# Reordered set-up and earlier hand-over of blocks 8 to 10 in a fused attention and expert layer

## Chip, cores and metric

The kernel runs on one core of one Trainium2 chip. The metric is device time in microseconds, from launch to the end of the core's work. The kernel is written by hand for each engine: SP (SyncE) only issues transfers, GpSimd (POOL), ScalarE (ACT), VectorE (DVE) and TensorE (PE) each have an instruction list of their own, and semaphores order them. An engine works through its list in order, so a wait holds back everything that is written behind it.

## What is computed

Input x has 2 batches of 4096 rows of 256 numbers. Layer 0 has two halves, each with a residual:

```
x = x + LN(attn(LN(x)))
x = x + LN(ffn(LN(x)))
attn: x = LN(x)*w+b; qk = silu(x Wqk' + bqk); v = silu(x Wv' + bv)
      four heads = rope(qk*gamma + beta): quad_q, lin_q, quad_k, lin_k
      in groups of 64: relu(quad_q quad_k'/64 + bias)^2 v
      over the batch:  lin_q (sum lin_k' v / n)
      out = silu(x Wg' + bg) * (both) ; out Wo' + bo ; LN
ffn:  gate over 32 experts, best 4 in the best 4 of 8 groups, capacity 1280;
      per expert silu(x w1) * (x w3) @ w2, plus a shared expert
```

The bias of the 64-row groups comes from 65 position numbers and is laid out as a Toeplitz matrix through a buffer in DRAM.

## The kernel before, in words

The 8192 rows are 16 blocks of 512 (g = 0 to 15, NB = 8 to a batch). `attention` (line 256) calls, on each engine, the same sequence of stage functions: `first_a`, then `step_a(0..7)` (queries, heads, values, local scores, the sum of lin_k' v in one PSUM bank), `last_a`, then `step_b(0..7)` (gate, blend with the finished sum, output projection, norms, routing, each with its own lag in blocks up to LAG = 4). The second batch starts while the first drains: `step_both(8..11)` does step_a of blocks 8 to 11 and the lagging norms and routing of blocks 4 to 7; `step_a(12..15)`, `step_b(8..15)`, `step_tail` and the expert phase (about 980 to 1753 us) follow.

A block's x goes this way: SP loads it into the one buffer xa (`next_x`, line 315, waits until the last block was normalised); VectorE's `x_stats` takes mean and variance; ScalarE's `sqrt_x` the root; VectorE's `x_scale` its inverse; GpSimd's `normalise` (L506) writes xn; TensorE's `turn_x` (L1476) transposes it; ScalarE's `x_out` copies it to xt; `queries` (L1484, L1486), `silu_u`, GpSimd's `heads` (L516, L521: gamma and beta), VectorE's `rotate` (L1050 to L1056: rope) and TensorE's `turn_heads` (L1506) follow. In step_both, `turn_xf` (L1646) transposes the rows that ScalarE's `norm_3` wrote (row, L765) for the router; `logits` (L1656) waits for the slot numbers of the block before (`slots`, dsti, L1240); `count` (L1680 on) waits for the chosen experts (hit, L1195). GpSimd's `scatter` (L495) sends rows to their expert's slots, 16 indirect transfers a block in two halves; `weigh_rows` (L544) multiplies by ln2_w ahead of `add_bias` and `stats_2`.

Set-up (lines 290 to 311, 636 to 647, 956 to 1009, 1448 to 1459): SP issues nine loads and ScalarE nine, on one semaphore for each engine (s_load, s_loada; the positions have s_pos). VectorE waits for all of them before the first scaling of weights by ln1_w:

```
            dve.wait_ge(s_load, 16 * 8)
            dve.wait_ge(s_loada, 16 * 9)
```

TensorE then makes the products of the raw weights with ln1_b (gate bias in bank 1, query bias in bank 0, value bias in bank 2), VectorE adds them to the biases, the value and output biases are split into a high and a low part (vbh, vbl), and `meet` (line 246) makes all five engines wait for each other. Only then does SP issue `load_x(xa, 0, ld_x)`.

Where the second batch comes in, x of block 8 is loaded in step_b(5), its statistics are in step_b(5), root and scale in step_b(6) and normalise(8) in step_b(6) behind weigh_rows; block 9 follows in step_b(6) and (7), block 10 at the end of step_b(7) and in step_both(8). xn is one buffer.

Of the kernel before, what the change touches and what calls it, by code (L numbers as in the profile page):

```python
# [4 lines left out]
P = 128  # L5
# [3 lines left out]
def build_program(nc, x, wqk_t, wv_t, wg_t, wo_t, ln1_w, ln1_b, bqk, bg, bv, bo, ln2_w, ln2_b,  # L9
# [47 lines left out]
    with ctx:  # L57
# [27 lines left out]
        xn = sb("xn", [P, TB, D], F32, c1)  # L85
# [160 lines left out]
        def meet(eng, name):  # L246

            eng.drain().then_inc(ph[name], 1)
            for other in ph:
                if other != name:  # L250
                    eng.wait_ge(ph[other], 1)
# [37 lines left out]
        def _(sp):  # L289
            sp.dma_start(pe_row[:, :], pos_emb.partition_broadcast(G64)).then_inc(s_pos, 16)  # L290
            for dst_, src in (
                (l1w[:, :], ln1_w), (l1b[:, :], ln1_b),
                (wraw[:, 0], wv_t.rearrange("(k p) n -> p k n", p=P)),
                (wraw[:, 1], wg_t.rearrange("(k p) n -> p k n", p=P)),
                (gbi[:, :], bg), (vb[:, :], bv.partition_broadcast(P)), (ob[:, :], bo.partition_broadcast(P)),
                (cst[:, :], consts),
            ):
                sp.dma_start(dst_, src).then_inc(s_load, 16)

            sp.wait_ge(s_ext, 5)  # L300
            W = 2 * G64 - 1
            sp.dma_start(toep_d[0:G64 * W].rearrange("(a c) -> a c", c=W), ext[:, 0:W]).then_inc(s_toep, 16)
            sp.wait_ge(s_toep, 16)
            src = toep_d[G64 - 1:G64 - 1 + G64 * (W - 1)].rearrange("(a c) -> a c", c=W - 1)[:, 0:G64]
            for q in range(2):
                sp.dma_start(toep[q * G64:(q + 1) * G64, q * G64:(q + 1) * G64], src).then_inc(s_tl, 16)
            meet(sp, "sp")

            def rows_at(t, g):
                return t[g * BLK:(g + 1) * BLK, :].rearrange("(t p) d -> p t d", p=P)  # L310

# [75 lines left out]
            def step_b(g, m, on):  # L387
# [3 lines left out]
                if g == NB - 3:  # L391
                    load_x(xa, NB, ld_x)
# [93 lines left out]
        def _(pool):  # L486
            meet(pool, "pool")

# [10 lines left out]
            def normalise(g):  # L499

                pool.wait_ge(d_rs, g + 1)
                if g % NB > 0:

                    pool.wait_ge(p_x, g * KD)
                for t in range(TB):
                    ins = nc.gpsimd.tensor_scalar(xn[:, t, :], xa[:, t, :], rs_a[:, t:t + 1], nm_a[:, t:t + 1],  # L506
                                                  ALU.mult, ALU.add)
# [126 lines left out]
        def _(act):  # L634
            for dst_, src in (
                (qraw[:, :, :], wqk_t.rearrange("(k p) n -> p k n", p=P)), (qb[:, :], bqk.partition_broadcast(P)),
                (wr[:, :, :], route_t.rearrange("(k p) n -> p k n", p=P)),
                (wo[:, :, :], wo_t.rearrange("(k p) n -> p k n", p=P)),
                (gam[:, :], gamma.partition_broadcast(P)), (bet[:, :], beta.partition_broadcast(P)),
                (cos[:, :, :], rope[0]), (sin[:, :, :], rope[1]), (tok_id[:, :], token_ids),  # L640
            ):
                act.dma_start(dst_, src).then_inc(s_loada, 16)

            act.wait_ge(s_dve, 13)
            nc.scalar.activation(vbh[:, :], vb[:, :], ACT.Copy).then_inc(s_act, 1)
            nc.scalar.activation(obh[:, :], ob[:, :], ACT.Copy).then_inc(s_act, 1)
            meet(act, "act")
# [181 lines left out]
            def step_b(g, m, on):  # L829
# [31 lines left out]
                if g == NB - 1:  # L861
                    sqrt_x(NB + 2)
# [92 lines left out]
        def _(dve):  # L955
            own = Own(dve, s_dve, 0)
            own.step(nc.vector.memset(eps[:, 0:1], EPS))
            own.step(nc.vector.memset(eps[:, 1:2], EPS * EPS))
            own.step(nc.vector.memset(hit_all[:, :], 0.0))
            own.step(nc.vector.memset(ones_b[:, :], 1.0))  # L960
            own.step(nc.vector.memset(ones_r[:, :].bitcast(F32), 1.0))
            own.step(nc.vector.memset(qb_f[:, :], 0.0))

            for z in (vb_r, ob_r, kvd, kvl, lq):
                nc.vector.memset(z[:, :].bitcast(F32), 0.0)

            dve.wait_ge(s_pos, 16)
            M, R = G64 - 1, MAXREL
            edge = pe_row[:, R:R + 1]
            nc.vector.tensor_copy(ext[:, 0:M - R], edge.to_broadcast([G64, M - R])).then_inc(s_ext, 1)  # L970
            nc.vector.tensor_copy(ext[:, M:M + R + 1], pe_row[:, 0:R + 1]).then_inc(s_ext, 1)
            nc.vector.tensor_copy(ext[:, M + R + 1:2 * G64], edge.to_broadcast([G64, 2 * G64 - M - R - 1])).then_inc(s_ext, 1)
            nc.vector.tensor_copy(ext[:, M - R:M], pe_row[:, R:0:-1]).then_inc(s_ext, 1)
            nc.vector.memset(toep[:, :], 0.0).then_inc(s_ext, 1)
            dve.wait_ge(s_load, 16 * 8)
            dve.wait_ge(s_loada, 16 * 9)

# [865 lines left out]
```

## Time and profile before

| | |
|---|---|
| runs (3), median | 1830.49 us (1827.22 to 1833.2) |
| the profiled execution, its own time | 1828.98 us |
| its span, first to last instruction | 1827.2 us |
| TensorE busy | 1608.8 us, 88% |
| VectorE, ScalarE, GpSimd busy | 54%, 50%, 53% |
| mean granted TensorE clock | 0.95 |
| scatter, L495 | 256 times, 1016 ns in the mean |

Times inside a row are us from the start of the span. In timeline rows the columns are start, busy time of the row's instructions, engine, line, operation, what is written and read, how many; in brackets the idle time of the engine just before and what ended it. SPq is SP's queue of transfers; its rows are issues, not transfers. Granted clock is a share of 2.4 GHz: 1.00 is that level and 0.50 is 1.2 GHz; what lies between is a mean over a stretch with both.

### The profile page before, as it was taken

The page shows a single profiled execution, that of the slowest core. Times are in us where ns is not written, and L with a number is a line of the kernel's source. Part 1 is how long each engine was busy: PE and PEld are TensorE (multiplying, and loading weights), DVE is VectorE, ACT ScalarE, POOL GpSimd, SP SyncE. Part 2 cuts the span into 40 slices and gives each one's busy share as a digit, 9 for nine tenths or more (in the row PEclk, how much of TensorE's full clock was granted, in tenths as well). Part 3 has the DMA queues.
Part 4 walks back from the last instruction along what each step waited for, and adds up shares of the span by engine and source line. Part 5 has one row for each costly group of instructions (what it writes and reads, how often), then busy time and mean ns, then how long its engine had stood idle before and what let it go on. Part 6 is the DMA issues. An engine that isn't in the chain of part 4 may idle for free.

```text
span 1827.2 us, 30332 instructions
## 1 busy us (share of the span) xinstructions
PE 1608.8 (88%) x11005; PEld 1392.9 (76%) x11005; DVE 992.7 (54%) x3036; ACT 916.1 (50%) x1693; POOL 961.4 (53%) x730
## 2 busy tenths in 40 slices
PE   3799999957699999768998999999999999999930
PEld 2555677754465777668998999999999999999930
DVE  3454146866573148676653555555555555555547
ACT  1343246643532356465654555555555555555545
POOL 0533012764468314743452777777777777676630
PEclk9999999977899999989998999999999999999975
DMA  3232324533445434535445576786777767667567
GB/s 118 81 139 92 144 93 166 201 130 113 160 151 189 157 126 146 182 116 171 137 145 191 156 158 148 172 191 139 162 162 185 174 153 174 161 153 155 121 149 249
DMA packets 176373, 279.14 MB, mean 153 GB/s; under 512 B 38460, under 2 KB 123880, under 8 KB 170590
## 3 DMA queue, kind: packets, MB, share of 16 engines
q1 hardware_dynamic: 107088, 193.91, 32.4%
q0 software_dynamic: 63168, 73.94, 19.2%
q10 hardware_dynamic: 5968, 9.34, 1.8%
q8 instruction: 89, 1.46, 0.3%
q14 instruction: 60, 0.48, 0.1%
HBM read 144.47 MB, written 186.52 MB: 181 GB/s over the span
## 4 chain that ended last, share of the span: by engine, by line
PE 78%; DVE 9%; ACT 6%; DMA 3%; POOL 2%; issue 2%; SPq 0%; POOLq 0%; ACTq 0%; DVEq 0%
PE bank L1467 14%; PE bank L1465 14%; PE bank L1466 14%; PE bank L1516 6%; PE bank L1619 5%; PE bank L1669 5%; PE bank L1551 4%; PE bank L1495 3%; PE bank L1637 3%; ACT yt L949 2%; PE bank L1486 2%; PE bank L1656 1%; DMA xa<-in_x 1%; DVE x2r L1429 1%; DVE st L1014 1%
## 5 line engine op out<-in xcount | busy, mean ns | idle before, releaser
L618 POOL DMA_INDIRECT y_d<-eo,sx x320 | 503.4, 1573 | 238.8 <-ACT eo L919 125.2
L1465 PE MATMUL bank<-eh,wh 128*128 128x256 f32 x1536 | 452.7, 295 | 0.0
L1467 PE MATMUL bank<-eh,wl 128*128 128x256 f32 x1536 | 436.9, 284 | 0.0
L1466 PE MATMUL bank<-el,wh 128*128 128x256 f32 x1536 | 436.8, 284 | 0.0
L495 POOL DMA_INDIRECT xe_d<-row,dsti x256 | 260.1, 1016 | 138.6 <-issue 75.5
L1465 PEld LDWEIGHTS bank<-eh,wh 128*128 128x128 f32 x1536 | 297.3, 194 | 0.0
L1466 PEld LDWEIGHTS bank<-el,wh 128*128 128x128 f32 x1536 | 297.2, 194 | 0.0
L1467 PEld LDWEIGHTS bank<-eh,wl 128*128 128x128 f32 x1536 | 296.4, 193 | 0.0
L1127 DVE TENSOR_TENSOR hf<-bank,sa 128x512 f32<-128x512 f32 x192 | 132.2, 688 | 187.4 <-ACT sa L722 187.4
L722 ACT ACTIVATE sa<-bank 128x512 f32<-128x512 f32 x192 | 114.7, 597 | 226.7 <-PE bank L1467 226.6
L1465 PE MATMUL bank<-wh,hh 128*128 128x256 f32 x768 | 218.1, 284 | 1.4 <-DVE hl L1132 1.4
L1467 PE MATMUL bank<-wh,hl 128*128 128x256 f32 x768 | 217.9, 284 | 0.0
L1466 PE MATMUL bank<-wl,hh 128*128 128x256 f32 x768 | 217.9, 284 | 0.0
L1132 DVE TENSOR_TENSOR hl<-hf,hh 128x512 fp32r<-128x512 f32 x192 | 132.9, 692 | 134.0 <-ACT hh L727 134.0
L727 ACT ACTIVATE hh<-hf 128x512 fp32r<-128x512 f32 x192 | 121.4, 632 | 165.4 <-DVE hf L1127 165.4
L1122 DVE TENSOR_TENSOR el<-bank,eh 128x512 fp32r<-128x512 f32 x192 | 132.2, 689 | 94.0 <-ACT eh L717 93.8
L544 POOL TENSOR_TENSOR yb<-yb,w2b 128x1024 f32<-128x1024 f32 x16 | 37.8, 2361 | 247.5 <-ACT yb L765 247.4
L1465 PEld LDWEIGHTS bank<-wh,hh 128*128 128x128 f32 x768 | 148.0, 193 | 1.6 <-DVE hl L1132 1.6
L1466 PEld LDWEIGHTS bank<-wl,hh 128*128 128x128 f32 x768 | 148.0, 193 | 0.0
L1467 PEld LDWEIGHTS bank<-wh,hl 128*128 128x128 f32 x768 | 148.0, 193 | 0.0
L919 ACT ACTIVATE eo<-bank,sx 128x256 f32<-128x256 f32 x320 | 131.6, 462 | 1.8 <-PE bank L1467 1.8
L1619 PE MATMUL bank<-xt,wg 128*128 128x512 f32 x256 | 121.5, 608 | 8.5 <-ACT gsb L760 8.2
(200 smaller groups left out, 2883.3 us busy)
## 6 DMA issues: line engine op xcount, KB each, us to landing
xg<-xe_d SPq DMA_DIRECT2D x160, 289.0 KB, 3.1
wld<-in_w SPq DMA_DIRECT2D x96, 256.0 KB
vt_d<-vt SPq DMA_DIRECT2D x16, 1024.0 KB, 4.0
vt<-vt_d SPq DMA_DIRECT2D x16, 1024.0 KB, 7.5
xa<-in_x SPq DMA_DIRECT2D x16, 512.0 KB, 4.0
xt_d<-xt SPq DMA_DIRECT2D x16, 512.0 KB, 3.2
xt<-xt_d SPq DMA_DIRECT2D x16, 512.0 KB, 5.9
xb<-in_x SPq DMA_DIRECT2D x16, 512.0 KB, 5.3
```

The source lines that it names most:

```text
L495: pool.indirect_dma_start(xe_d, bass.IndirectOffsetOnAxis(ap=dsti[q][:, j:j + 1], axis=0), rowb[q][:, j // TOPK, :], None, bounds_check=NS ...
L618: pool.indirect_dma_start(y_d, bass.IndirectOffsetOnAxis(ap=sx[buf][:, t, 0:1], axis=0), eo[buf][:, t, :], None, bounds_check=NT - 1, oob_ ...
L722: nc.scalar.activation(sa[q][:, :, :], bank[bk][:, :].rearrange("p (k n) -> p k n", k=KD), ACT.Silu) \
L727: nc.scalar.activation(hh[q][:, :, :], hf[q][:, :, :], ACT.Copy).then_inc(a_hh, 1)
L919: ins = nc.scalar.activation(eo[buf][:, t, :], bank[6 + c % 2][:, t * D:(t + 1) * D], ACT.Copy, scale=sx[buf][:, t, 1:2].bitcast(F32))
L1122: nc.vector.tensor_tensor(el[q][:, :, :], bank[bk][:, :].rearrange("p (k n) -> p k n", k=KD), eh[q][:, :, :].bitcast(F32), ALU.subtract).t ...
L1127: nc.vector.tensor_tensor(hf[q][:, :, :], bank[bk][:, :].rearrange("p (k n) -> p k n", k=KD), sa[q][:, :, :], ALU.mult).then_inc(d_hf, 1)
L1132: nc.vector.tensor_tensor(hl[q][:, :, :], hf[q][:, :, :], hh[q][:, :, :].bitcast(F32), ALU.subtract) \
L1465: nc.tensor.matmul(dst_, ah, bh, start=start, stop=False, **kw)
L1466: nc.tensor.matmul(dst_, ah, bl, start=False, stop=False, **kw)
L1467: return nc.tensor.matmul(dst_, al, bh, start=False, stop=stop, **kw)
L1619: ins = nc.tensor.matmul(bank[c % 2][:, :], wg[:, k, c * P:(c + 1) * P], xt[g % 2][:, k, :], start=(k == 0), stop=(k == KD - 1))
```

## The change

1. **Set-up.** `meet` goes. Every load has a semaphore of its group (s_lq query weights and ln1, s_lc constants, s_lh gamma and beta, s_lr rope, s_lv value, s_lg gate and output bias, s_lo output and router weights and token numbers). SP's order is ln1_b, x(0), ln1_w, constants, positions, value weights, value bias, gate weights, gate bias, output bias; ScalarE keeps six loads ahead and issues three after its first root. The work of VectorE's and TensorE's set-up moves into `first_a`, between the stages of blocks 0 to 2. The memsets of kvd and lq go, the gate bias product is made in bank 7.
2. **Blocks 8 to 10.** Loads, statistics, root, scale and normalise of these blocks move one step_b earlier. xn becomes two buffers. In step_b(7) GpSimd does heads(8) ahead of weigh_rows(6) and takes the second half of scatter(2), which leaves step_b(6).
3. **step_both.** ScalarE does roots, scales and norm_3 ahead of query_high, VectorE does scales ahead of q_and_k, GpSimd does its half scatter ahead of weigh_rows.

```diff
 SP set-up and first_a
+            for dst_, src, done in (
+                (l1b[:, :], ln1_b, s_lq), (xa[:, :, :], rows_at(x, 0), ld_x), (l1w[:, :], ln1_w, s_lq),
+                (cst[:, :], consts, s_lc), (pe_row[:, :], pos_emb.partition_broadcast(G64), s_pos),
+                (wraw[:, 0], ..., s_lv), (vb[:, :], ..., s_lv),
+                (wraw[:, 1], ..., s_lg), (gbi[:, :], bg, s_lg), (ob[:, :], ..., s_lg),
+            ):
+                sp.dma_start(dst_, src).then_inc(done, 16)
             def first_a(b):
-                load_x(xa, 0, ld_x)
+                bias_out()
                 next_x(1)
+                bias_in()
                 store_xt(0)
                 next_x(2)
 SP step_b
-                if g == NB - 3:
+                if g == NB - 4:
                     load_x(xa, NB, ld_x)
...
+                if g == NB - 3:
+                    next_x(NB + 1)
                 if g == NB - 2:
-                    next_x(NB + 1)
+                    next_x(NB + 2)
                 if g == NB - 1:
                     store_xt(NB)
-                    next_x(NB + 2)
 GpSimd
-                if g % NB > 0:
-                    pool.wait_ge(p_x, g * KD)
+                if g % NB > 1:
+                    pool.wait_ge(p_x, (g - 1) * KD)
             def step_b(g, m, on):
+                if g == NB - 1:
+                    heads(NB)
                 if on[1]:
                     weigh_rows(g - 1)
+                if g == NB - 3:
+                    normalise(NB)
                 if g == NB - 2:
-                    normalise(NB)
+                    normalise(NB + 1)
                 if g == NB - 1:
-                    heads(NB)
-                    normalise(NB + 1)
+                    scatter(NB - 6, 1)
                 if on[4] and g != NB - 1:
                     scatter(g - 4, 0)
+                if on[4] and g != NB - 1 and g != NB - 2:
                     scatter(g - 4, 1)
             def step_both(g, m, on):
                 normalise(g + 2)
                 heads(g + 1)
+                scatter(3 + m // 2, m % 2)
                 if on[1]:
                     weigh_rows(g - 1)
-                scatter(3 + m // 2, m % 2)
 ScalarE step_both
                 x_out(g + 1, 5)
                 turn(g - 4, 0)
+                if on[3]:
+                    roots(g, on)
+                    scales(0, g)
+                    norm_3(g - 3)
                 query_high(g, m)
                 silu_u(g + 1, 5)
                 for t in range(TB):
                     values(g, t)
                 expo(g - 4)
-                if on[3]:
-                    roots(g, on)
                 sqrt_x(g + 3)
-                if on[3]:
-                    scales(0, g)
-                    norm_3(g - 3)
 VectorE first_a, without the small operations
+                (memsets; s_lq) bmat, wq
                 x_stats(0)
+                (s_pos) ext, toep
                 x_scale(0)
+                (s_pe 1) qb, qb_f; (s_lv) wv
                 x_stats(1)
+                memsets
                 x_scale(1)
+                (s_lg) wg; (s_lc) tri
                 x_stats(2)
+                (s_pe 2) vb
                 x_scale(2)
+                (s_act 1) vbl, vb_r, vb_r; (s_lr)
                 rotate(0)
+                (s_pe 3) gb; (s_act 2) obl, ob_r, ob_r; (s_tl) bias_s; (s_lo)
 VectorE step_b: x_stats(8), (9), (10) in steps 4, 6, 7; x_scale in 5, 6, 7
 VectorE step_both
+                if on[3]:
+                    scales(0, g)
                 q_and_k(g)
                 q_low(g)
                 less_max(g - 4, routing, 2, 0)
                 groups(g - 4, routing)
-                if on[3]:
-                    scales(0, g)
 TensorE
             def first_a(b):
+                query_bias()
+                pe.wait_ge(s_lc, 16)
                 turn_x(0, 5)
+                pe.wait_ge(s_dve, SET["q"])
                 queries(0, 5)
+                value_bias()
+                gate_bias()
```

## Rows read from the trace of the kernel before

**Rows 1.** Timeline of the set-up, 0 to 75 us, all engines

```profile
1.36 0.57 SPq L298 DMA_DIRECT2D l1w<-in_ln_w  x1
...
14.98 0.36 DVE L979 COPY bmat<-l1b 128x128 f32<-128x128 f32 x2 [7.08 <-DMA cst<-in_consts]
...
19.72 3.73 PE L1458 MATMUL bank<-wraw,bmat 128*128 128x512 f32 x4
...
25.24 0.69 DVE L996 TENSOR_TENSOR vbl<-vb,vbh 128x512 fp32r<-128x512 f32 x1 [0.74 <-ACT obh L646]
...
28.55 10.85 SPq L313 DMA_DIRECT2D xa<-in_x  x2
...
32.70 1.40 DVE L1014 BATCH_NORM_STATS2 st_a<-xa 128x6 f32<-128x256 f32 x4 [4.28 <-DMA xa<-in_x]
...
52.16 1.41 DVE L1014 BATCH_NORM_STATS2 st_a<-xa 128x6 f32<-128x256 f32 x4 [6.29 <-DMA xa<-in_x]
...
58.95 1.97 PE L1506 MATMUL bank<-cst,hr 128*128 128x128 f32 x8 [8.79 <-DVE hr L1056]
```

**Rows 2.** Windows by step: stretch, length; PE, PEld, DVE, ACT, POOL busy; clock; DMA

```profile
382.20:398.90 16.70, 0.00 (x1) 0.03 (x1) 6.41 (x12) 6.48 (x12) 13.06 (x9) 0.54 0.38 121
398.90:424.40 25.50, 23.76 (x93) 17.83 (x93) 13.31 (x69) 7.27 (x13) 7.77 (x6) 0.70 0.18 63
424.40:462.10 37.70, 26.83 (x116) 16.91 (x115) 24.15 (x99) 16.10 (x29) 22.35 (x20) 0.73 0.42 142
462.10:492.20 30.10, 22.75 (x115) 14.15 (x115) 20.27 (x89) 13.93 (x25) 14.44 (x14) 0.83 0.40 143
492.20:522.60 30.40, 23.05 (x115) 14.23 (x114) 22.92 (x94) 12.21 (x21) 15.04 (x14) 0.83 0.35 126
541.00:558.00 17.00, 17.00 (x77) 9.87 (x76) 6.93 (x13) 6.00 (x11) 14.75 (x14) 1.00 0.41 152
```

**Rows 3.** TensorE's waits, 300 to 545 us: total, times, longest

```profile
PE bank L1646 <- ACT row L765: 19.2, 3, 6.4
...
PE bank L1656 <- DVE dsti L1240: 3.5, 1, 3.5
```

**Rows 4.** Timeline, 377 to 552 us, around step_both

```profile
386.38 1.08 ACT L809 ACTIVATE yo<-bank 128x512 f32<-128x512 f32 x2
...
386.49 2.34 POOL L544 TENSOR_TENSOR yb<-yb,w2b 128x1024 f32<-128x1024 f32 x1 [3.01 <-ACT yb L765]
...
393.53 5.12 POOL L506 TENSOR_SCALAR xn<-xa,rs_a,nm_a 128x256 f32<-128x256 f32 x4
...
427.27 0.23 DVE L1024 RECIPROCAL rs_b<-sd_b 128x12 f32<-128x12 f32 x1 [10.84 <-ACT sd_b L775]
...
499.70 1.94 PE L1646 MATMUL bank<-cst,row 128*128 128x128 f32 x8 [6.41 <-ACT row L765]
...
503.06 5.27 PE L1495 MATMUL bank<-vt,hr 128*64 128x512 f32 x8
...
523.66 3.65 PE L1495 MATMUL bank<-vt,hr 128*64 128x512 f32 x8
```

**Rows 5.** Transfers issued in 0 to 75 us: size each, median us to landing

```profile
xa<-in_x SPq DMA_DIRECT2D x4, 512.0 KB, 4.1
...
wraw<-in_wv_t SPq DMA_DIRECT2D x1, 512.0 KB, 6.1
```

**Rows 6.** Timeline of step_b(5) to step_b(7)

```profile
333.54 2.37 POOL L544 TENSOR_TENSOR yb<-yb,w2b 128x1024 f32<-128x1024 f32 x1 [1.61 <-ACT yb L765]
...
339.94 0.69 DVE L1151 TENSOR_TENSOR og<-bank,gsb 128x512 f32<-128x512 f32 x1 [0.92 <-PE bank L1637]
...
345.56 0.39 PE L1667 MATMUL bank<-ob_r,ones_r 128*128 128x256 f32 x1 [0.78 <-DVE og L1151]
...
364.54 0.98 POOL L495 DMA_INDIRECT xe_d<-row,dsti  x1 [0.30 <-issue]
...
366.31 1.41 DVE L1014 BATCH_NORM_STATS2 st_a<-xa 128x6 f32<-128x256 f32 x4 [2.97 <-DMA xa<-in_x]
```

More of the change, by code:

```diff
@@ L244, in wait @@
                 self.eng.wait_ge(self.s, self.base + self.n)
[L246 to L251, printed above, removed]
+        SET = {"eps": 2, "bmat": 9, "q": 12, "vb": 19, "v": 22, "gb": 23}
         LAG = 4
@@ L955, in _ @@
         def _(dve):
[L956 to L965, printed above, removed]
@@ L1005, in _ @@
-            dve.wait_ge(s_tl, 32)
-            own.wait()
-            own.step(nc.vector.tensor_tensor(bias_s[:, :], toep[:, :], off_block, ALU.add))
-            meet(dve, "dve")
             def stats(own_, src, st, mv, tiles, done):
@@ new lines, in first_a @@
+                dve.wait_ge(s_lq, 64)
+                for k in range(KD):
+                    own.step(nc.vector.tensor_copy(bmat[:, k, :], l1b[:, k:k + 1].to_broadcast([P, P])))
+                assert own.n == SET["bmat"]
+                for k in range(KD):
+                    ins = nc.vector.tensor_scalar(wq[:, k, :], qraw[:, k, :], l1w[:, k:k + 1], None, ALU.mult)
+                own.step(ins)
+                x_stats(0)
+                dve.wait_ge(s_pos, 16)
+                M, R = G64 - 1, MAXREL
@@ new lines, in first_a @@
+                x_scale(0)
+                dve.wait_ge(s_pe, 1)
+                own.step(nc.vector.tensor_tensor(qb[:, :], bank[0][:, 0:QK], qb[:, :], ALU.add))
+                own.wait()
+                own.step(nc.vector.tensor_copy(qb_f[0:1, :], qb[0:1, :]))
+                assert own.n == SET["q"]
+                dve.wait_ge(s_lv, 32)
+                for k in range(KD):
+                    ins = nc.vector.tensor_scalar(wv[:, k, :], wraw[:, 0, k, :], l1w[:, k:k + 1], None, ALU.mult)
@@ L1090, in first_a @@
+                own.step(ins)
                 x_stats(1)
+                own.step(nc.vector.memset(hit_all[:, :], 0.0))
+                own.step(nc.vector.memset(ones_b[:, :], 1.0))
+                own.step(nc.vector.memset(hit_was[:, :], 0.0))
                 x_scale(1)
+                dve.wait_ge(s_lg, 48)
+                for k in range(KD):
+                    ins = nc.vector.tensor_scalar(wg[:, k, :], wraw[:, 1, k, :], l1w[:, k:k + 1], None, ALU.mult)
+                own.step(ins)
@@ L1092, in first_a @@
+                dve.wait_ge(s_lc, 16)
+                own.step(nc.vector.tensor_copy(tri[:, :], cst[:, P:2 * P]))
                 x_stats(2)
+                dve.wait_ge(s_pe, 2)
+                own.step(nc.vector.tensor_tensor(vb[:, :], bank[2][:, :], vb[:, :], ALU.add))
+                assert own.n == SET["vb"]
                 x_scale(2)
-                rotate(0)
+                dve.wait_ge(s_act, 1)
+                own.wait()
+                own.step(nc.vector.tensor_tensor(vbl[:, :], vb[:, :], vbh[:, :].bitcast(F32), ALU.subtract))
@@ new lines, in first_a @@
+                own.wait()
+                own.step(nc.vector.tensor_copy(vb_r[0:1, :], vbh[0:1, :].bitcast(F32)))
+                own.step(nc.vector.tensor_copy(vb_r[32:33, :], vbl[32:33, :].bitcast(F32)))
+                assert own.n == SET["v"]
+                dve.wait_ge(s_lr, 32)
+                rotate(0)
+                dve.wait_ge(s_pe, 3)
+                own.step(nc.vector.tensor_tensor(gb[:, :], bank[7][:, 0:KH], gbi[:, :], ALU.add))
+                assert own.n == SET["gb"]
+                dve.wait_ge(s_act, 2)
@@ new lines, in first_a @@
+                own.step(nc.vector.tensor_tensor(obl[:, :], ob[:, :], obh[:, :].bitcast(F32), ALU.subtract))
+                own.step(nc.vector.tensor_copy(ob_r[0:1, :], obh[0:1, :].bitcast(F32)))
+                own.wait()
+                own.step(nc.vector.tensor_copy(ob_r[32:33, :], obl[32:33, :].bitcast(F32)))
+                dve.wait_ge(s_tl, 32)
+                own.step(nc.vector.tensor_tensor(bias_s[:, :], toep[:, :], off_block, ALU.add))
+                dve.wait_ge(s_lo, 48)
+                own.wait()
```

167 lines of the change are left out of this document (77 added, 90 removed).

## The prediction

> **What bounds the kernel now.** I read the profile table first: TensorE is busy 88% of the span, so only the stretches where it is not busy can be shortened by reordering. The slices show two near the change: the first 60 us and 380 to 525 us. In the second the granted clock falls too, so idle time there costs twice.
>
> The timeline of the set-up [rows 1] shows a barrier in effect. The first derived tile, bmat, runs only at 14.98, when the last of 17 loads lands; x for block 0 is issued at 28.55, after every engine has met; its statistics start at 32.70 and the first transposed heads reach TensorE at 58.95. The reader should see that the row at 58.95 waits on VectorE's rotation, that on statistics of the third x block (52.16), that on a load. Weights are not in that chain.
>
> For 380 to 525 I took the windows by TensorE's steps [rows 2], then its waits [rows 3]. Between step_b(7) and step_both(8) it does nothing for 16.7 us, clock 0.54, waiting for xn of block 9. After that three steps each lose 6.4 us waiting for ScalarE's normalised row, and 3.5 us go once to the slot numbers. Clocks are 0.70 to 0.83 there, while step_a at 541 is busy 17.00 of 17.00 us at 1.00. Eight transpositions take 1.94 just after such a wait, and add_kv 5.27, against 3.65 at full clock [rows 4].
>
> **Set-up, from VectorE's statistics of x(0) to turn_heads(0).** Before: 32.70 to 58.95, 26.25 us [rows 1]: three x loads, each behind GpSimd's normalise of the last. That chain stays. What changes is its start and what is put into it.
>
> Start. x is SP's second load; the second issue starts at 1.36 [rows 1]. One x load alone lands 4.1 us after its issue, a weight of the same 512 KB with both queues full after 6.1 [rows 5]. That gives 5.4 to 7.4; I take 6.8, since ScalarE's queue has 0.35 MB of small loads beside it from the start. The Trainium skill (DMA: Bandwidth & Descriptors, "Issuing engines are not separate DMA queues") says that loads of different issuers share the same 16 DMA engines and interleave. By that the second row is the one that holds here and "x first" is first on one queue only; by the lone row the end would come 1.4 us sooner. VectorE waits for l1w just behind x, then makes bmat (0.36 [rows 1]) and wq (about as long): statistics at 7.8. Worst bound: x lands as late as the last load, 14.9, the start of bmat; best: 6.3.
>
> What is added in the chain: the value bias now stands between x_scale(2) and rotate(0): ScalarE's copy, vbl (0.69 [rows 1]) and two copies of single rows, 2.0 us with the handovers. So turn_heads(0) comes at 7.8 + 26.25 + 2.0 = 36.05, **22.9 us sooner** (15.8 to 24.4 by the bounds).
>
> Costed at nothing: the five ext operations lie under ScalarE's root; wv and wg scalings and the memsets under loads of x(1) and x(2), which VectorE waits 6.3 us for [rows 1]; dropped memsets were under weight loads already. The value products (3.73 [rows 1]) and gate products follow queries(0), while TensorE would otherwise wait for the rotation; without that cover they would cost 7. gb, the output bias rows and bias_s follow rotate(0), while TensorE turns heads for 1.97; some 0.3 us may show. New VectorE waits (s_lv, s_lg, s_lc, s_lr, s_tl, s_lo) have queued behind them the statistics of x(1) and x(2), but their loads were issued by 11 us, against need at 18 or later. SP's bias_out and bias_in stand ahead of next_x(1), next_x(2) and store_xt(0) and wait for less than these. ScalarE's three late loads (1.5 us of issuing) lie under the first normalise.
>
> **Blocks 8 to 10, steps b4 to b7.** x_stats(8), about 1.8 us, moves to b4 and leaves b5: nothing on balance. In b6 x_stats(9) stands before gated(2). Its load follows normalise(8), which follows weigh_rows(4) on GpSimd (from 333.54): load issued about 338, landed 342, statistics done 344; gated(2), which waits behind them now, was over by 340.6 [rows 6]. What is left of the delay after stats_2, which lies before gated(3), is 2.2 us: TensorE's output product of b6, at 345.56 after a wait of 0.78 for VectorE [rows 6], comes **2.2 later**. b7 had this stall already (2.97 for x at 366.31 [rows 6]) and keeps it. On SP, next_x(9) now stands before load_v(7), which moves by some 5 us and had most of a step in hand: covered. Scatter(1) on GpSimd starts 2 us later and still ends before b6's weigh_rows is ready.
>
> **Start of step_both(8).** Before: weigh_rows(6) at 386.49, heads(8), normalise(9) at 393.53 for 5.12, TensorE at 398.90 [rows 4, 2]. After: xn(9) is ready since about 364; TensorE waits only for ScalarE's copy of block 7's output rows, 387.5 [rows 4] + 2.2 = 389.6. Gain 9.3 net of the stall. heads(8) runs before weigh_rows(6): rotate(8) ends near 393.4. Scatter(2,1), eight times 1.28 (0.98 and 0.30 before it [rows 6]), is moved past both, to 391.7 to 401.9; normalise(10) behind it is over by 404 to 407 and turn_x(10) wants it at 414.
>
> **Steps 8 to 11.** ScalarE does the root and norm_3 before query_high, silu_u and values instead of after, VectorE's scales before q_and_k. VectorE had idled 10.84 us for that root [rows 4]. Step by step, from the windows:
> Step 8, 25.5: starts as cold as before and now holds the root and norm_3; TensorE has transposes, queries and logits to do meanwhile, and only values from the third tile on need ScalarE. I take 24.7.
> Step 9, 37.7: minus 6.4 for the row, minus 1.8 for work no longer done cold, plus 2.3: weigh_rows(7) now stands behind scatter(3,0) (10 us), add_bias(7), stats, slots(4) wait for it and the wait of 3.5 for the slot numbers grows to 5.8. 31.8.
> Step 10, 30.1: minus 6.4, minus 2.3 of cold turning and add_kv (at most half of 1.94, and 5.27 less 3.65 [rows 4]). 21.4.
> Step 11, 30.4: minus 6.4, minus 3.1 cold, plus 2.4: what is late next is the hit mask behind rotate(11). 23.3.
> Sum 101.2 against 123.7: **22.5 us**. Bounds: nothing, if the root is as late as before; 35, if no wait is left and all is at full clock. VectorE's busy time in steps 9 to 11, 24.2, 20.3 and 22.9 [rows 2], is a floor; 21.4 and 23.3 stand just above it. From step 12 on TensorE is busy all the time [rows 2], so an earlier start there should pass through to the end.
>
> **Sum.** 22.9 + 9.3 + 22.5 = 54.7. Against the profiled execution, 1828.98: 1774.3. It is 1.5 below the median of the runs, so for a median **1776**.
>
> **Rivals.**
> - *The row wait becomes a root wait.* VectorE's scales come after add_bias, three statistics and slots; if these are as late as ScalarE's values were, the three 6.4 us return under another name. For: VectorE is busy 24.15 of 37.7 us in step 9 and gets the new weigh_rows wait. Against: its 10.84 us idle. Gain 22.9 + 9.3: 1798.
> - *The clock stays up.* I charge cold work for most of step 8 and the logits and values of step 9; without it 13 us less: 1763. For: the hole before step 8 shrinks from 16.7 to 5.3. Against: in the 30 us steps 6.4 of waiting was enough for a mean of 0.83.
> - *x is not really first.* If the load is shared so that x lands with the weights (14.9), set-up gives 15.8: 1783.
> - *Slower: TensorE does not come up to 2.4 GHz after the new, piecemeal start.* Between 8 and 36 us it now gets bias products, transposes and queries in scraps, then step_a. A step_a is 17 us of unbroken TensorE work at 1.00 [rows 2]; at the 1.2 GHz level that is 17 more. It decides from the fourth such step (4 x 17 = 68 against 54.7); five cold steps give 1861. Against: after a hole with a mean of 0.54 step 8 itself had 0.70 [rows 2].
>
> **Chances.** Forecast 0.60 (1768 to 1786 with its own bounds), root wait 0.16, clock up 0.12, x late 0.07, slower 0.03, and 0.02 that losses meet the gains within 0.3% (5.5 us, about what measuring this kernel can tell from none). Range 1761 to 1799 takes in the first four. Faster 0.95, same 0.02, slower 0.03.
>
> **What would show it.** Right: x_stats(0) near 8, turn_heads(0) near 36, weights still landing after; TensorE's wait before step_both(8) near 5 and on ScalarE's yo; no wait on row in steps 9 to 11, but one on dsti in step 9 and on hit in step 11; a load wait before x_stats(9). Wrong: x landing past 10; rs_b still waiting 10 us on sd_b; x_stats(9) holding b6 by more than 4 us; steps 12 to 15 longer than 17.5, which would mean that GpSimd's scatters give the gain back.

## The result, and the profile after

The changed kernel takes **1783.01 us** (median of 4 runs, 1781.31 to 1787.51), the kernel before 1828.86 on the same chip (4 runs, 1826.07 to 1833.20). The ratio is 0.975 (95% interval 0.972 to 0.978): 46 us less. The forecast was 1776, the range 1761 to 1799; the gain came out 9 us smaller than the 54.7 forecast.

The head of the page of the profile after, and two of its lines of 40 slices:

```profile
span 1780.9 us, 30317 instructions
...
PE 1601.2 (90%) x11005; PEld 1390.0 (78%) x11005; DVE 997.1 (56%) x3034; ACT 915.3 (51%) x1692; POOL 965.7 (54%) x730
...
PE   4999999877999998688998999999999999999920
...
PEclk8999999978999999799999999999999999999965
```

TensorE does the same work in a span that is 46.3 us shorter (1827.2 to 1780.9). The two weak stretches of the slices have both shrunk. The windows by TensorE's steps, to be laid beside [rows 2]; the first is the hole ahead of step 8, then steps 8 to 12 (columns as there):

```profile
365.50:370.78 5.28, 0.00 (x1) 0.01 (x1) 1.52 (x1) 5.16 (x11) 5.07 (x2) 0.58 0.14 50
370.78:397.90 27.12, 24.26 (x92) 18.72 (x93) 23.50 (x84) 11.06 (x18) 20.27 (x18) 0.64 0.39 132
397.90:432.02 34.12, 23.59 (x115) 15.47 (x115) 26.69 (x106) 16.17 (x29) 21.72 (x17) 0.80 0.44 149
432.02:455.87 23.85, 22.07 (x116) 14.13 (x115) 20.40 (x86) 14.10 (x25) 16.04 (x14) 0.93 0.52 180
455.87:476.99 21.12, 20.35 (x115) 13.12 (x114) 17.73 (x79) 9.76 (x16) 18.31 (x16) 1.00 0.53 188
476.99:494.52 17.53, 17.53 (x91) 10.40 (x90) 13.26 (x56) 8.80 (x14) 15.02 (x15) 1.00 0.49 181
```

The hole went from 16.7 to 5.3 us, steps 8 to 11 from 123.7 to 106.2, the clock of steps 10 and 11 from 0.83 to 0.93 and 1.00. TensorE's waits from 0 to 545 us, beside [rows 3]:

```profile
PE bank L1534 <- DVE hr L1005: 12.1, 2, 9.3
PE bank L1691 <- DVE dsti L1255: 10.8, 2, 9.0
PE bank L1702 <- DVE og L1166: 10.3, 8, 5.2
...
PE bank L1502 <- ACT yo L814: 5.3, 1, 5.3
PE bank L1715 <- DVE hit L1210: 3.8, 3, 1.6
```

The wait for ScalarE's row, 19.2 us in all, is gone. What stands there now is the wait for dsti (9.0 in step 9), and a new one of 5.2 for og, VectorE's gated products, in block 6. The timeline of the set-up, beside [rows 1]:

```profile
1.17 0.42 SPq L295 DMA_DIRECT2D xa<-in_x  x1
...
6.92 0.36 DVE L1047 COPY bmat<-l1b 128x128 f32<-128x128 f32 x2 [4.43 <-DMA l1w<-in_ln_w]
...
7.53 1.40 DVE L963 BATCH_NORM_STATS2 st_a<-xa 128x6 f32<-128x256 f32 x4
...
27.79 1.41 DVE L963 BATCH_NORM_STATS2 st_a<-xa 128x6 f32<-128x256 f32 x4 [5.92 <-DMA xa<-in_x]
...
30.88 0.78 DVE L1091 TENSOR_TENSOR vbl<-vb,vbh 128x512 fp32r<-128x512 f32 x1 [0.42 <-ACT vbh L689]
...
37.22 1.97 PE L1534 MATMUL bank<-cst,hr 128*128 128x128 f32 x8 [9.28 <-DVE hr L1005]
```

The first turned heads come at 37.22 instead of 58.95, 21.7 us sooner. Block 6 and step 9, where the changed kernel has its new waits (timeline, SP, POOL, VectorE and TensorE):

```profile
313.58 2.36 POOL L544 TENSOR_TENSOR yb<-yb,w2b 128x1024 f32<-128x1024 f32 x1
315.92 3.12 POOL L505 TENSOR_SCALAR xn<-xa,rs_a,nm_a 128x256 f32<-128x256 f32 x4
...
319.07 0.37 SPq L312 DMA_DIRECT2D xa<-in_x  x1
...
323.60 1.40 DVE L963 BATCH_NORM_STATS2 st_a<-xa 128x6 f32<-128x256 f32 x4 [4.98 <-DMA xa<-in_x]
...
328.88 0.58 PE L1702 MATMUL bank<-ob_r,ones_r 128*128 128x256 f32 x1 [5.22 <-DVE og L1166]
329.25 3.38 PE L1704 MATMUL bank<-wo,og 128*128 128x256 f32 x8
...
407.77 2.36 POOL L544 TENSOR_TENSOR yb<-yb,w2b 128x1024 f32<-128x1024 f32 x1
...
410.16 2.63 DVE L1280 TENSOR_TENSOR yb<-yb,b2b 128x1024 f32<-128x1024 f32 x1 [4.25 <-POOL yb L544]
...
418.14 3.62 PE L1691 MATMUL bank<-wr,xft 128*128 128x32 f32 x16 [8.97 <-DVE dsti L1255]
```

In block 6 the chain is weigh_rows(4), normalise(8), the load of x (319.07 to 323.60), x_stats(9), the gated products, og. In step 9 it is weigh_rows(7) behind the scatter, add_bias, two statistics, slots, dsti, logits; the first logits then run at 3.62 us, against 1.9 at full clock.

Where the gain arose, by the starts of the same instruction in both traces: 21.1 us at the first gate products of block 0 (196.7 to 175.6), 28.1 at the start of step 8 (398.90 to 370.78), 45.6 at the end of step 11 (522.6 to 477.0). From there to the end it is 1304.6 us before and 1303.9 after: nothing is lost or won behind the change.

### The profile page after: what moved, and what is told of

Read it like the earlier page. It is cut to its first block, busy times and chain, and to the rows that moved or that the text cites. A ratio compares the mean times of both kernels' runs of the same rounds, so it can differ in the third digit from the quotient of the medians.

```text
span 1780.9 us, 30317 instructions
## 1 busy us (share of the span) xinstructions
PE 1601.2 (90%) x11005; PEld 1390.0 (78%) x11005; DVE 997.1 (56%) x3034; ACT 915.3 (51%) x1692; POOL 965.7 (54%) x730
## 4 chain that ended last, share of the span: by engine, by line
PE 77%; DVE 10%; ACT 7%; DMA 2%; POOL 2%; issue 2%; ACTq 0%; POOLq 0%; SPq 0%; DVEq 0%
PE bank L1493 14%; PE bank L1491 14%; PE bank L1492 14%; PE bank L1546 6%; PE bank L1654 5%; PE bank L1586 5%; PE bank L1704 4%; PE bank L1523 3%; PE bank L1672 3%; ACT yt L953 2%; DVE st L963 2%; PE bank L1512 1%; PE bank L1691 1%; DVE x2r L1445 1%; DMA xa<-in_x 1%
## 5 line engine op out<-in xcount | busy, mean ns | idle before, releaser
L494 POOL DMA_INDIRECT xe_d<-row,dsti x256 | 268.2, 1048 | 137.6 <-issue 73.3
```

The lines of the kernel that those rows point to most:

```text
L494: pool.indirect_dma_start(xe_d, bass.IndirectOffsetOnAxis(ap=dsti[q][:, j:j + 1], axis=0), rowb[q][:, j // TOPK, :], None, bounds_check=NS ...
```

## The experiments

A step begins with TensorE's turn_x, as in the windows; a row of the table gives, from the profile of each kernel, where step 8 begins, the lengths of steps 8 to 11, where step 11 ends, and the median of the timed runs.

| kernel | step 8 at | 8 | 9 | 10 | 11 | end of 11 | median |
|---|---|---|---|---|---|---|---|
| before | 398.9 | 25.5 | 37.7 | 30.1 | 30.4 | 522.6 | 1829 to 1830 |
| changed | 370.8 | 27.1 | 34.1 | 23.9 | 21.1 | 477.0 | 1783.0 |
| e1 set-up only | 377.9 | 25.5 | 38.0 | 30.3 | 30.5 | 502.2 | 1808.7 |
| e2 order only | 391.1 | 27.4 | 34.1 | 21.1 | 24.5 | 498.1 | 1803.8 |
| e3 late roots | 370.4 | 27.5 | 41.1 | 30.4 | 30.6 | 500.0 | 1807.3 |
| e4 x_stats(9) later | 368.1 | 27.3 | 34.1 | 21.1 | 24.5 | 475.1 | 1781.6 |
| e5 slots first | 369.6 | 27.5 | 29.1 | 24.8 | 24.3 | 475.3 | 1780.7 |
| e6 weigh_rows first | 369.6 | 27.5 | 30.8 | 24.2 | 21.3 | 473.4 | 1780.6 |
| e7 both | 369.6 | 27.4 | 27.1 | 26.2 | 24.1 | 474.4 | 1780.6 |
| e8 idle matmuls | 368.7 | 27.1 | 34.1 | 23.8 | 22.4 | 476.2 | 1786.3 |
| e9 experts first too | 368.5 | 27.3 | 26.8 | 27.2 | 20.2 | 470.0 | 1777.4 |
| e10 rotate(0) first | 367.1 | 27.3 | 34.1 | 23.8 | 21.2 | 473.6 | 1780.7 |
| e11 idle, filled | 368.5 | 27.1 | 30.7 | 27.2 | 20.2 | 473.7 | 1781.2 |
| e12 combined | 367.2 | 27.5 | 26.2 | 28.4 | 20.2 | 469.5 | 1776.0 |

Two kernels with the same steps 8 to 11 as the changed one (e4, e10) and e2 need 106.5 to 107.0 us for them against 106.2, and the ten kernels with the changed set-up begin turn_x(7) at 140.2 to 141.6 us: differences of a microsecond or so between two traces are not read. From the end of step 11 to the end of the span all need 1302.5 to 1305.4 us, but e8 1308.0.

### e1 and e2: the two halves

```diff
 e1: the changed kernel, but
-        xn = [sb(f"xn{i}", [P, TB, D], F32, c1) for i in range(2)]
+        xn = sb("xn", [P, TB, D], F32, c1)
 ...
 (step_b and step_both of all engines as before)
 e2: the kernel before with just these parts of the change
```

> The kernel before with the rebuilt set-up alone (blocks 8 to 10, the single xn and step_both as before). Theory: what the set-up gains at the first turn_heads (21.7 us in the profile of the changed kernel) is carried to the end untouched, since nothing behind it waits for a fixed moment: 1828.9 - 21.5 = 1807, ratio 0.988. The prediction's own figure of 22.9 would give 1806. Rival: part of it is eaten by a wait in blocks 4 to 7 or in steps 8 to 11 that hangs on a transfer: 1812 to 1820. Rival: the set-up carries more than its own part, because the second xn and the earlier block 8 count for little: below 1800.

> The kernel before with all of the change but the set-up: blocks 8 to 10 sooner, two xn, ScalarE's roots and third normalisation early in step_both, POOL's scatter ahead of weigh_rows. Theory: the two halves add up, so this one gives the rest of the 45.9 us: 24 us, 1805, ratio 0.987; in its trace x_stats(9) again waits about 5 us for its load and TensorE's output product of block 6 about 5. Rival: the halves are not independent (the trace of the changed kernel differs in block 6 because everything runs 21 us sooner): then this one gains 28 to 30 (1799 to 1801) as the 54.7 - 22.9 of the prediction had it, with the wait in block 6 near 2.

**Measured.** e1: 1808.67 us, ratio 0.989 (0.987 to 0.990), 21.8 less than before; its steps 8 to 11 are those of before. e2: 1803.76, ratio 0.986 (0.984 to 0.987), 26.7 less. 21.8 and 26.7 are 48.5, and the whole change gives 46 to 47.5 (1828.9 or 1830.5 less 1783.0): the halves add up within the runs' spread. At the end of step 11 they are 20.4 and 24.5 of the 45.6 us; 26.7 lies between the 24 of e2's theory and the 28 of its rival. TensorE's longest waits of e2 from 270 to 560 us:

```profile
PE bank L1661 <- DVE dsti L1244: 9.7, 2, 9.0
PE bank L1672 <- DVE og L1155: 6.0, 5, 3.2
```

The wait for dsti does not come from the earlier set-up. That for og is 3.2 instead of 5.2, but this does not show that the rest comes from the set-up: e5 to e9 and e11, with the changed set-up and nothing edited in block 6, have 3.0 to 3.7 there as well, and e3 and e10 have 5.0. So what e2 expected of block 6 is not decided.

### e3: the early roots undone

```diff
 ScalarE step_both
                 turn(g - 4, 0)
-                roots(g, on); scales(0, g); norm_3(g - 3)
                 query_high(g, m)
 ...
                 expo(g - 4)
+                roots(g, on)
                 sqrt_x(g + 3)
+                scales(0, g); norm_3(g - 3)
 VectorE step_both: scales(0, g) behind groups
```

> The changed kernel with one part undone: in step_both ScalarE takes its roots and the third normalisation behind the value evictions again, and VectorE its scales behind groups. Theory: the wait for ScalarE's row, 6.4 us in each of steps 9 to 11 of the kernel before, comes back, and the chain that moved ahead in step 8 goes back: 12 to 18 us slower, 1795 to 1801, with TensorE's turn_xf waiting on row again. Rival (the second of the prediction's): the early roots only put the wait for the mean and variance in the place of the row wait, so undoing them costs half: 5 to 8 us, 1788 to 1791. Rival: it costs nothing, the gain in steps 8 to 11 came from the sooner blocks 8 to 10 alone: 1783.

**Measured.** 1807.27 us, ratio 0.988 (0.986 to 0.989): 24 us slower than the changed kernel, more than either theory said. TensorE's waits, 270 to 560 us:

```profile
PE bank L1682 <- ACT row L770: 19.2, 3, 6.4
...
PE bank L1692 <- DVE dsti L1256: 6.2, 1, 6.2
```

The row wait is back to the last digit, 3 times 6.4. Steps 8 to 11 take 129.6 us, 23.4 more than with early roots and 5.9 more than before the change; 2.7 of the 5.9 is the dsti wait (6.2, where [rows 3] has 3.5). So the early roots are worth more than the whole gain of 17.5 in these steps: without them the sooner blocks 8 to 10 would have cost there.

### e4: the load wait of block 6

```diff
 VectorE step_b
-                if g == NB - 2:
-                    x_stats(NB + 1)
                 gated(g, 2, on[1])
 ...
                 gated(g, 3, on[1])
+                if g == NB - 2:
+                    x_stats(NB + 1)
```

> The changed kernel with x_stats(9) of block 6 moved behind VectorE's fourth gated product. Theory: the wait of 4.98 us for the load of x no longer stands ahead of the gated products, so TensorE's wait of 5.2 us for og in block 6 goes, and with it the slow clock behind it; the load has landed by then: 4 to 5.5 us faster, 1778 to 1779. Rival: block 6 is bound by its normalisations and the root all the same, or the later x_stats delays normalise(9) and the load for block 10, so the wait turns up in block 7: within 1.5 us of 1783.

**Measured.** 1781.60 us, ratio 0.973 (0.972 to 0.975); the interval overlaps that of the changed kernel. The wait itself went, and the wait in block 7 grew (timeline of TensorE; before the edit 5.22 and 0.43):

```profile
324.40 0.38 PE L1702 MATMUL bank<-ob_r,ones_r 128*128 128x256 f32 x1 [0.79 <-DVE og L1166]
...
352.13 0.38 PE L1702 MATMUL bank<-ob_r,ones_r 128*128 128x256 f32 x1 [1.75 <-DVE og L1166]
```

From turn_x(7) to turn_x(8) the trace is 3.0 us shorter, from there to step 8 it is 1.3 longer, and steps 8 to 11 are 0.8 longer: of 5 us of visible waiting less than 2 were the kernel's, and the time is the rival's. Against e5 to e9 and e11, where the wait was 3.0 to 3.7, step 8 begins only 0.2 to 0.7 us sooner after turn_x(7).

### e5, e6, e7: what stands ahead of dsti

```diff
 VectorE step_both (e5, e7)
+                if m > 0:
+                    slots(g - 5, 2, TB * E)
                 add_bias(g - 2); stats_2(g - 2); stats_3(g - 3); stats_1(g - 1)
-                if m > 0:
-                    slots(g - 5, 2, TB * E)
 POOL step_both (e6, e7)
-                scatter(3 + m // 2, m % 2)
                 weigh_rows(g - 1)
+                scatter(3 + m // 2, m % 2)
```

> The changed kernel with VectorE's slots moved ahead of add_bias and the three stats in step_both. Theory: the 9.0 us that TensorE's logits wait for dsti in step 9 are not slots' own work (1.9 us) but the queue ahead of it, add_bias waiting for POOL's weigh_rows and then the stats; with slots in VectorE's idle time the dsti wait goes. ScalarE's root still waits for the same stats, so the first value eviction of step 9 comes as late as now (423) and step 9 shrinks by 3 to 4 us only, step 10 by up to 1.8: 1778 to 1780. Rival: the dsti wait is the whole of it, and step 9 shrinks by 9: 1773 to 1775. Rival: slots as such delays the stats and roots of steps 10 and 11, same or slower: 1782 to 1785.

> The changed kernel with POOL's weigh_rows ahead of the half scatter in step_both again, as before the change (only step 8 has a weigh_rows). Theory: yb comes 2.9 us sooner (404.8 instead of 407.8, where it now waits for the last scatter), add_bias no longer runs beside a normalise (2.63 us against 1.22), so the dsti wait of step 9 falls from 9.0 to about 4.7 and the kernel by 4: 1779. Rival: the scatter, now 11 us later, pushes normalise(11) and heads(10) past their turn, and the time is the same or worse: 1783 to 1787.

> Both: slots first and weigh_rows first. Theory (the queue ahead of slots and of ScalarE's root is what lengthens step 9): the dsti wait goes and the root comes 4.3 us sooner, so step 9 shrinks by about 8: 1774 to 1776. If slots alone had already given all, this equals it; if weigh_rows alone had, likewise.

**Measured.** 1780.66, 1780.58 and 1780.55 us, ratios 0.974, 0.973 and 0.974 (all within 0.972 to 0.975). Step 9 did about what the theories said: 5.0, 3.3 and 7.0 us shorter. But steps 10 and 11 together were 4.2, 0.5 and 5.3 longer, and none of the three times is as low as forecast: e7, expected at 1774 to 1776, gains no more than e5 or e6. TensorE's waits of e7, 300 to 530 us:

```profile
PE bank L1715 <- DVE hit L1210: 7.8, 3, 4.2
...
PE bank L1544 <- ACT vt L676: 2.8, 1, 2.8
PE bank L1691 <- DVE dsti L1255: 0.5, 1, 0.5
```

The dsti wait is gone; the count products wait for hit instead, and in step 9 the value products for vt, which ScalarE writes. weigh_rows ahead of the scatter (e6) keeps most of what it gains, 2.8 of 3.3.

### e8 and e11: the clock behind the waits

```diff
 TensorE step_both
                 if m == 0:
+                    idle_work(3, 8)      # e11: 22
                     pe.wait_ge(a_yo, NB * 2)
 ...
                 queries(g + 1, 5)
+                if m == 1:
+                    idle_work(6, 17)     # e11: 38
                 pe.wait_ge(d_rec, g - 4)
```

> The changed kernel with matmuls of no use (128x512, results overwritten) on TensorE in two waits: 8 ahead of the wait for yo before turn_x(9) (5.3 us) and 17 ahead of the wait for dsti in step 9 (9.0 us); nothing else is changed. Theory: the data decide when these waits end, but the work behind them runs at half the clock (0.50 from 366 to 390, 0.50 at 418 to 422); with the clock kept up, turn_heads, queries, logits and the first value products take 6 us less in step 8 and 2.8 in step 9, of which ScalarE's late u (390.9, 422.8) leaves 1.2 and 2.3: 1779 to 1781. Rival: TensorE itself is the bound there and all of it comes out: 1774. Rival: the clock was no part of it: 1783.

> The earlier run with matmuls of no use, with 22 and 38 of them, so that they fill the wait for yo (5.3 us at 0.235 us each: 5.2) and the wait for dsti (9.0 us: 8.9); the 8 and 17 of before took half of what I had reckoned (2.07 and 4.13 us), left 3.4 and 5.0 us of waiting, and the clock was 0.50 behind both. Theory: with nothing left of the waits the clock stays at 1.00 behind them; steps 8 to 11 fall from 106.2 to about 102.7 us, because ScalarE's late u leaves only part of the 8.8 us of slow work. Rival: TensorE is the bound behind the waits: below 99. Rival: it changes nothing in steps 8 to 11 (105 to 107), VectorE's and ScalarE's chains set their length. The end time can be 2 to 3 us off, as in the run before, where the later stages took that much more.

**Measured.** e8: 1786.33 us, ratio 0.977 (0.975 to 0.978). This lies outside all that was expected, and it tells little: the idle work filled less than half of each wait (3.4 and 5.0 us were left), the clock behind it was 0.50 as before, steps 8 to 11 took 107.5, and the loss lies behind step 11 (1308.0 us for 1303.9), where nothing was edited; its cause is open. e11: 1781.16, ratio 0.974 (0.973 to 0.975). Its timeline in step 8 and in step 9:

```profile
368.54 1.09 PE L1502 MATMUL bank<-cst,xn 128*128 128x128 f32 x8 [0.22 <-ACT yo L814]
369.47 1.04 PE L1681 MATMUL bank<-cst,row 128*128 128x128 f32 x8
375.15 1.97 PE L1534 MATMUL bank<-cst,hr 128*128 128x128 f32 x8 [4.64 <-DVE hr L1005]
...
406.81 8.90 PE L1758 MATMUL bank<-vb_r,ones_r 128*128 128x512 f32 x38
415.55 1.86 PE L1691 MATMUL bank<-wr,xft 128*128 128x32 f32 x16
```

In step 8 the clock stayed up for the transposes and fell in the wait for hr that follows, which grew by what they had saved: step 8 is 27.1 as before. In step 9 it stayed up, logits took 1.86 instead of 3.62, and the step is 3.5 shorter, as forecast; step 10 is 3.4 longer (a wait of 1.9 us for hit, and logits at the slow clock again). So the slow clock lengthens step 9 but hardly the sum: 105.2 against 106.2, as the second rival had it.

### e9: hit ahead of the rotation

```diff
 VectorE step_both (on top of e7)
                 x_stats(g + 3)
+                experts(routing)
                 rotate(g + 1)
-                experts(routing)
                 scores(g)
```

> The kernel with slots first and weigh_rows first, and in step_both VectorE's experts ahead of rotate as well. In that kernel step 9 was 7 us shorter than in the changed kernel and steps 10 and 11 together 5.3 us longer: the count products waited 4.2 and 2.3 us for hit, which VectorE writes behind rotate (3.9 us). Theory A, VectorE's order is what binds: hit comes 3.9 us sooner, the hit waits go and the products for kv cover the later hr; steps 8 to 11 fall from 104.8 to about 98 us, 1774. Theory B, VectorE's amount of work binds (22.8 of 27.1 us, 22.7 of 26.2 and 19.2 of 24.1 us busy in steps 9 to 11): the wait turns up at another result of VectorE (hr, dsti or the low part), steps 8 to 11 stay above 102 us, 1778 to 1781.

**Measured.** 1777.37 us, ratio 0.972 (0.970 to 0.973). Steps 8 to 11 take 101.5 us, between the two theories. TensorE's waits, 300 to 530 us, and VectorE's load in steps 9 and 10 (third busy column):

```profile
PE bank L1544 <- ACT vt L676: 2.8, 1, 2.8
PE bank L1691 <- DVE dsti L1255: 2.7, 2, 2.3
PE bank L1510 <- ACT xt L660: 1.0, 1, 1.0
PE bank L1715 <- DVE hit L1210: 0.4, 1, 0.4
```
```profile
395.83:422.66 26.83, 22.61 (x115) 13.98 (x115) 22.70 (x78) 15.96 (x29) 17.19 (x16) 0.94 0.52 182
422.66:449.82 27.16, 24.10 (x115) 15.28 (x115) 24.02 (x113) 14.09 (x25) 17.92 (x16) 0.87 0.48 166
```

The hit wait is gone (0.4), so order was part of it; TensorE waits for dsti, vt and xt in its place, with VectorE busy 85 and 88% of the two steps. That VectorE's amount of work is the rest was not tried by taking work from it, and stays open.

### e10 and e12: the set-up again, and all together

```diff
 VectorE first_a
+                (s_pe 2) vb
                 x_stats(2)
-                (s_pe 2) vb
+                (s_lr) rotate(0)
                 x_scale(2)
                 (s_act 1) vbl, vb_r, vb_r
-                (s_lr) rotate(0)
```

> The changed kernel with rotate(0) of the set-up put right behind x_stats(2), ahead of x_scale(2) and of the split of the value bias, whose first addition moves ahead of x_stats(2). Theory: the prediction's 2.0 us for the value bias ahead of rotate(0) was too little; it and x_stats(2) hold rotate(0) from 28.5 (heads(0) of POOL done) to 33.1. Without them turn_heads(0) starts at about 33.7 instead of 37.2, and the kernel gains 3 to 3.5: 1779.5 to 1780. Rival: values(0) then waits for its bias, or the queries of block 1 for their xt, and nothing is gained: 1783.

> Five edits together, each run before: slots first, weigh_rows first and experts ahead of rotate in step_both; rotate(0) behind x_stats(2) in the set-up; x_stats(9) behind the fourth gated product in block 6. Theory: the set-up's 3.5 us (shown at turn_x(7)) is carried to the end as the rebuilt set-up's 21 us were, steps 8 to 11 give their 4.7 (106.2 to 101.5), and the later x_stats(9) about 1: 1783 - 9 = 1774, and 1772 to 1775 with what the runs differ by. Rival: with VectorE as the bound of steps 8 to 11, what blocks 6 and 7 gain is lost there again: 1776 to 1778.

**Measured.** e10: 1780.70 us, ratio 0.973 (0.972 to 0.975). TensorE's row:

```profile
33.56 1.97 PE L1534 MATMUL bank<-cst,hr 128*128 128x128 f32 x8 [5.47 <-DVE hr L1005]
```

33.56 for the 33.7 expected; turn_x(7) and the end of step 11 both come 3.4 to 3.5 us sooner than in the changed kernel's trace, so this is kept. Against all ten kernels with the changed set-up it is 2.3 to 3.7 us at turn_x(7), and the timed median shows 2.3.

e12 (e9, e10 and e4): 1776.00 us, ratio 0.971 (0.970 to 0.972) to the kernel before, against 0.972 to 0.978 for the changed kernel: the fastest of all, 7 us better, though the intervals just touch. Of the 9 us expected 2 are missing. The time is the rival's, but steps 8 to 11 took 102.2 us, near the 101.5 expected; the loss is ahead of them: turn_x(7) is 4.5 us sooner than in the changed kernel and turn_x(8) 6.9, but step 8 only 3.6: block 7, from turn_x(8) on, took 20.8 us instead of 17.4. What the later x_stats(9) wins in block 6 is lost there, as in e4 but by more. Half of the 3.4 us is TensorE's wait for og in block 7, 2.1 instead of 0.4 us (1.75 in e4); the other half is TensorE's own work, 13.3 us instead of 11.7 (11.7 in e4 too), at a granted clock of 0.82 behind that wait (349.6 to 359.0) where the changed kernel has 1.00 (354.8 to 364.0).

## Why the prediction was right, and where its terms were off

Against the sum 22.9 + 9.3 + 22.5 the trace has 21.1 + 7.0 + 17.5: the mechanisms held in the main, and each term was put too high, by 1.8, 2.3 and 5.0 us.

**The bound and the set-up held.** x landed at 6.8 (issue 1.17 and 5.6 us), as forecast; the statistics began at 7.53 for 7.8. The lone row of [rows 5] would have put the landing 1.4 us sooner. The Trainium skill (DMA: Bandwidth & Descriptors, "Issuing engines are not separate DMA queues") says that loads of different issuers run on the same 16 DMA engines and interleave; the trace agrees: 5.6 us beside the other loads, against 4.1 alone. The set-up came out at 21.7 for 22.9: x_stats(0) to x_stats(2) took 20.3 us instead of 19.5, and the value bias cost 2.6 instead of 2.0 ahead of rotate(0). That 2.0 was too low by the trace before already: vbh, vbl and the two copies of rows take 2.15 us there, and 2.75 now. The products of the biases were hidden, as said. e1 shows that the 21 us reach the end, e10 that 2.3 to 3.7 more lay in the order of rotate(0) and the value bias, which I had costed but not questioned.

**Block 6 was mis-sized.** The term that failed: TensorE's output product of b6 "comes 2.2 later". By block 6's length, from its first gate products to those of block 7, it was 5.4 (29.9 us against 24.5). The landing of x, which I put 2.7 us too early, is the larger part: weigh_rows(4) stood behind the last scatter (ended 313.55, its data ready at 312.3), normalise(8) took 3.12 us and the load 4.5. And after 5.2 us of waiting the first products of 8 took 3.38 us instead of 1.89, which the term had left out. This was named as a sign of error (over 4 us), and it showed. But the size is not fixed: in e6 to e9 and e11, whose edits lie elsewhere, the wait is 3.0 to 3.2, just the 2.2 forecast on top of the 0.78 of before, and the block is 28.5 to 28.9 us long, since the products behind the wait are slow there too (timeline of e9):

```profile
326.58 0.39 PE L1702 MATMUL bank<-ob_r,ones_r 128*128 128x256 f32 x1 [3.16 <-DVE og L1166]
326.80 3.44 PE L1704 MATMUL bank<-wo,og 128*128 128x256 f32 x8
```

In the three traces with 5 us (the changed kernel, e3, e10) POOL's normalise(8) takes 3.12 us; in e2, e5 to e9 and e11 it takes 2.15, and VectorE's dsti just ahead is the longer one (3.5 to 4.6 us for 3.0). That is about half of the difference; the rest is open. e4 shows that the kernel paid less than 2 us for the longer wait.

**The start of step 8 held.** TensorE waits 5.3 us for yo, as forecast. The 9.3 came out at 7.0: the hole shrank by 11.4 us, block 6 grew by 5.4 where 2.2 was charged, and block 7 shrank by 1.4.

**Steps 8 to 11: mechanism right, sum 17.5 for 22.5.** No row wait, a dsti wait in step 9, a hit wait in step 11, all as forecast; step 12 at 17.5 and 1.00. The failing terms:
- Step 8, 24.7 forecast, 27.1 measured. TensorE idles 2.86 us in it, all for hr of rotate(8), which was to end 3.8 us into the step (393.4 less 389.6) and ended 6.5 into it (377.25 less 370.78). heads(8) was not late: it began 5.1 us ahead of the step, and heads and rotate had taken 9.0 in the hole before, which makes 3.9. What I had wrong are their durations: the second product of heads took 3.21 us instead of 2.34 and the first operation of rotate 2.83 instead of 0.69, each beside work of the other engine (last section). The wait for hr is 2.8 to 3.2 us in every kernel with the new order (4.6 in e11), but no run moved these operations apart, so that its cause is read from the rows and not tried. VectorE's busy time in the step rose from 13.3 [rows 2] to 23.5 us, which I had looked at for steps 9 to 11 only, but it idled 2.24 us for heads(8) ahead of rotate(8).
- Step 9, 31.8 and 34.1. The growth of the dsti wait was put at 2.3 and is 5.5 (3.5 to 9.0). To weigh_rows behind the scatter, which e6 puts at 3.3 us of step 9, comes add_bias at 2.63 us beside POOL's normalise (1.22 in step 8).
- Steps 10 and 11, 44.7 and 45.0 together: right in the sum by luck. Step 10 took 23.9 for 21.4 and step 11 21.1 for 23.3; e2 and e4, with the same code in these steps, took 21.1 and 24.5. The hit wait, put at 2.4 for step 11, is 0.8 us there (2.45 in e2 and e4).

**The rivals.** The root wait did not take the row wait's place on TensorE: ScalarE does wait 9 us for the statistics, but VectorE waits 0.4 us for the root in step 8 and not at all in step 9, where it had waited 10.8 [rows 4]. e3 puts the early roots at 23 us, more than I gave them. "The clock stays up" fell: the clock was 0.50 up to 390 in step 8, as charged. In e11 it stayed up in step 9, and the 3.5 us won came back in step 10; what it would give in step 8 no run shows, since there it fell in e11 too. "x is not really first" has 1783, the very time measured, but this is chance: x landed at 6.8 and not at 14.9. That TensorE stays at 1.2 GHz fell too: from turn_x(2) on each step_a takes 17.2 us. The load order by itself (x at its old place among the loads) was not tried.

**What was wrong in the method.** I priced each wait by itself and added. e5, e7, e9 and e11 shorten step 9 by 3.5 to 7.3 us, and 2.4 to 5.3 of it come back in steps 10 and 11, at another result of VectorE. How much of this is VectorE's work and how much its order is open beyond what e9 showed.

## What to carry to other kernels

Before pricing a wait that goes, look how busy the engine behind it is in that very step after the move, counting what the move brings into the step; here, with that engine busy 84 to 88% of a step, its next result was late instead. In a stage that is one chain of loads, whatever stands between the last load and the first use counts (3.7 us here at the first turned heads, by reordering), and a gain ahead of a fully busy stretch reaches the end. A visible wait of 5 us may be worth less than 2: only the run without it tells. And the same code can wait 3 or 5 us in two traces, so look at several before explaining one.

## What was not expected of the hardware

VectorE's operations stretch beside GpSimd's. In the changed kernel (timeline, start and duration):

```profile
368.05 3.21 POOL L520 TENSOR_TENSOR hd<-hd,bet 128x1024 f32<-128x1024 f32 x1
...
371.22 2.35 POOL L544 TENSOR_TENSOR yb<-yb,w2b 128x1024 f32<-128x1024 f32 x1
...
371.29 2.83 DVE L999 TENSOR_TENSOR hr<-hd,cos 128x512 f32<-128x512 f32 x1 [2.24 <-POOL hd L520]
...
374.04 0.68 DVE L1000 TENSOR_TENSOR prod<-hd,sin 128x512 f32<-128x512 f32 x1
...
377.31 1.97 PE L1534 MATMUL bank<-cst,hr 128*128 128x128 f32 x8 [2.86 <-DVE hr L1005]
...
440.52 1.40 DVE L1245 TENSOR_TENSOR hit_all<-hit_all,hsum 128x32 f32<-128x32 f32 x1
```

The first operation of rotate(8) started 0.07 us after POOL's product and ended 0.55 after it, 2.83 us instead of 0.68; TensorE's turn_heads(8) waited for it. The sum of 32 counts took 1.40 us beside a normalise and 0.18 elsewhere. It goes the other way too: POOL's second product of heads(8) took 3.21 us instead of 2.34, with VectorE's sum for x2b running from 367.53 to 369.05. The Trainium skill (SBUF — State Buffer, "Who interferes with whom") says that a VectorE instruction with two SBUF inputs contends with a GpSimd instruction that reads SBUF for a shared pair of ports, that the pair is locked by one of them, and that the order of issue decides which one is blocked; these rows agree. What I had taken as fixed durations depends on where POOL's work falls.

The clock: in step 8 TensorE turned heads and did queries and logits from 377.3 to 387.7 without a gap (10.39 of 10.40 us busy), all at 0.50, the 1.2 GHz level; it rose during the value products that follow, between 390 and 391 (0.86 in that microsecond, 1.00 in the next).
